# One stage for the self attention and the top-k cross attention, and scores spread by transfers in the first expert layer

## The diff under test

Three edits, whose core is shown below.

1. Self and low run in one stage, `layers2_3`. A step (a, s) takes self for batch a and low for batch s = a - 9; a runs from -2 to 86, so there are 10 steps in which DVE has only self, 54 with both, then low alone, then the router's end. Self's banks change: its k and v move to bank 4, its weighted values to bank 7; low's scores and self's share banks 0 to 3 in turn. ACT now copies self's scores to on-chip memory, POOL subtracts the maxima and spreads k for both; ACT adds the bias of k and v and writes x. The layernorm scales of low are computed by POOL for each four batches as they leave self (`low_deviations`). In low the absolute value is taken before the turn, by ACT on two halves of 616.
2. In the first expert layer the normalised scores are turned once in float32 (`turn_scores`), copied by ACT, written by SP to a small table in DRAM and read back spread over 64 partitions each, 2 MB for a group, into `wide`. The splitting in parts and the matmuls with `pick` are gone. The routing runs two groups ahead instead of one.
3. The zeros are written one transfer (1 MB) for each batch in L0_xattn (`clear_part`) and no longer in the first expert layer.

```diff
-    dve.tensor_copy(parts[:, :, 0:E], sc).then_inc(q["hi"], 1)
...
-    dve.tensor_copy(parts[:, :, 2 * E:3 * E], rest).then_inc(q["parts"], 1)
...
+                for half in range(2):
+                    sp.dma_start(wide[64 * half:64 * half + 64, u, :].rearrange("f (p n) -> f p n", n=N),
+                                 table.rearrange("(p h) n -> h p n", h=2)[half].partition_broadcast(64)) \
+                        .then_inc(q[f"wide{u}"], 16)
...
+            def turn_scores(i):
+                pe.wait_ge(q["prob"], i + 1)
+                if i >= 1:
+                    pe.wait_ge(q["scTs"], i)
+                pe.transpose(PS[0:G * E, 4, 0:S], r.sc[:, i % 2, :], m.IDENT[:, :]).then_inc(q["scT"], 1)
...
-                pe.matmul(PS[:, 4, :], pick[:, p * 128:(p + 1) * 128], r.partsT[:, u, :],
-                          start=True, stop=True).then_inc(q["up"], 1)
...
-                        dve.tensor_tensor(hid[:, v, :], gu[:, v, :], PS[:, 4, :], ALU.mult).then_inc(q["hid"], 1)
+                        dve.tensor_tensor(hid[:, v, :], gu[:, v, :], wide[:, u, p * N:(p + 1) * N], ALU.mult) \
+                            .then_inc(q["hid"], 1)
...
+                clear_part(sp, m, zero, i)
...
+    DELTA = 9
+    LAST = B + max(4, router.last + 1 - B)
...
+            for a in range(-2, DELTA + LAST):
+                step(a, a - DELTA)
...
+            def self_less_maxima(i):
+                t3 = T_s[:, i % 2, :].rearrange("p (h c) -> p h c", c=S)
+                pool.wait_ge(Z["mx"], i + 1)
+                pool.tensor_tensor(t3, t3, bcast(mx_s[:, i % 2, :], 2, S), ALU.subtract).then_inc(Z["T"], 1)
...
+            def step(a, s):
+                router.pool_first(pool, s)
+                if real(a - 2):
+                    self_bias(a - 2)
+                if real(s):
+                    low_bias(s)
+                if real(a + 1):
+                    self_cut(a + 1)
+                if real(s):
+                    low_distances(s, 0)
+                if real(a):
+                    self_less_maxima(a)
+                if a >= 6 and a % 4 == 2 and real(a - 3):
+                    low_deviations((a - 6) // 4)
+                if real(a + 1):
+                    self_spread_k(a + 1)
+                if real(s + 1):
+                    low_spread_k(s + 1)
+                if real(s):
+                    low_distances(s, 1)
+                router.pool_end(pool, s)
```

More of the change, by code:

```diff
@@ L1227 @@
 N = G * S
-ROWS = 72
 PAD = 8
@@ L1472, in down @@
             def down(i, p):
                 pe.wait_ge(q["hid"], nth_part(i, p, NP))
-                if p == 0:
-                    if past(i, 1):
-                        pe.wait_ge(q["total"], q.nth("total", i, 1))
-                last = pe.matmul(PS[:, 5, :], w2[:, p, :], hid[:, p % 2, :], start=(p == 0), stop=(p == NP - 1))
-                last.then_inc(q["down"], 1)
-            def turn_total(i, u):
-                pe.wait_ge(q["total"], q.nth("total", i))
-                pe.wait_ge(q["lt"], q.nth("lt", i, -1, NG))
+                if p == 0 and i >= 1:
+                    pe.wait_ge(q["total"], i)
@@ L1483, in turn_total @@
+                pe.matmul(PS[:, 5, :], w2[:, p, :], hid[:, p % 2, :], start=(p == 0), stop=(p == NP - 1)) \
+                    .then_inc(q["down"], 1)
+            def turn_total(i):
+                pe.wait_ge(q["total"], i + 1)
+                pe.wait_ge(q["lt"], min(i + 2, NG - 1) + 1)
                 for g in range(G):
-                    last = pe.transpose(PS[:, 7, g * D:(g + 1) * D], total[:, u, g * S:(g + 1) * S], m.IDENT[:, :])
+                    last = pe.transpose(PS[:, 7, g * D:(g + 1) * D], total[:, i % 2, g * S:(g + 1) * S], m.IDENT[:, :])
@@ L1485, in turn_total @@
                 last.then_inc(q["totalT"], 1)
[L1487 to L1488 removed]
+            for s in range(-2, NG + 1):
                 for p in range(NP):
                     if real(s, NG):
[L1491 removed]
+                        up(s, p)
                     if p == 0 and real(s - 1, NG):
@@ L2821, in layer3 @@
         hid = sb("hid", [CAP, 2, 4 * I])
-        q = Signals(ctx, nc, "e3", [
-            "coded", "meta", "in0", "in1", "in2", "in3", "xT", "xTs",
-            "up", "gate", "hid", "hidT", "hidTs", "down", "rank", "ress", "held", "sent0", "sent1", "sent2", "sent3",
-            "last", "lastin", "far", "pair", "c0", "c1", "c2", "c3", "four", "sum", "out0", "out1", "out2", "out3",
-            "loaded"])
         PS = m.PS
@@ L3245, in laid_out @@
     out["c_width_features"] = width.T
-    row, pair = np.arange(72), np.arange(8)
-    half = 2 * pair[None, :, None] + (f // 64)[None, None, :]
-    out["c_pick_pairs"] = ((row[:, None, None] % 16 == half) & (row[:, None, None] < 48)).astype(np.float32)
     for dh in (8, 16):
```

955 lines of the change are left out of this document (801 added, 154 removed), and 8 rows, old and new, of tables (L, m).

## The computation

```python
# L0_ffn: 16 experts, top 4, every expert on every token
probs = softmax(x @ gate_w.T); topk_w, topk_idx = top_k(probs, 4)
scores = (topk_w / sum(topk_w)) placed at topk_idx
act = silu(einsum('th,ehi->tei', x, w1)) * einsum('th,ehi->tei', x, w3)
out = einsum('teh,te->th', einsum('tei,eih->teh', act, w2), scores)
# L2_ffn ("self"): 8 heads of 16 over the 128 tokens, four token blocks of
# halving width, a second layernorm inside
attn = softmax(q @ k.T * scale); out = (attn @ v) @ o_w + o_b + x
# L3_xattn ("low"): 16 heads of 8 over 77 context rows, low-rank projections
scores = q @ k.T * scale
attn = softmax over the 64 largest of the 77 scores; out = (attn @ v) @ Wo + bo
# L3_ffn: 64 experts, top 4, capacity 128 per expert
```

## Baseline

| | |
|---|---|
| median of 3 runs | 3887.02 us (3886.4 to 3891.39) |
| profiled execution, device time | 3887.59 us |
| its span in the profile | 3885.8 us |
| busy: PE, DVE, ACT, POOL | 76%, 77%, 58%, 48% |
| mean granted PE clock | 0.857 of full speed |

### Its profile

The page is one execution under the profiler, slowest core; times in us unless marked ns, Lnnn a source line. Parts: engine busy times, 40 slices in busy tenths (PEclk is TensorE's granted clock), DMA queues, the critical chain, the costliest instruction groups (busy, mean ns, idle before and its releaser), DMA issues. The chain is left out here.

```text
span 3885.8 us, 78038 instructions
## 1 busy us (share of the span) xinstructions
PE 2962.6 (76%) x23501; PEld 1869.2 (48%) x23501; DVE 3009.3 (77%) x12214; ACT 2259.2 (58%) x4496; POOL 1882.8 (48%) x2125
## 2 busy tenths in 40 slices
PE   3777776899979999699399967886777677677357
PEld 1222222444447777354277655554555555555245
DVE  6999998566667787343688867886999999999456
ACT  4999998333336666243266645664666666666230
POOL 5777776000013656577344452223236666666661
PEclk9999999999989999799699989998566766666585
DMA  2000000850000000153300000000001110000037
GB/s 76 5 5 5 5 5 19 374 250 1 1 14 14 27 28 27 46 142 114 97 15 15 15 13 1 2 2 12 12 25 50 33 31 7 5 5 4 1 101 228
DMA packets 161160, 177.79 MB, mean 46 GB/s; under 512 B 71906, under 2 KB 136324, under 8 KB 153323
## 3 DMA queue, kind: packets, MB, share of 16 engines
q1 hardware_dynamic: 128108, 140.65, 11.7%
q0 software_dynamic: 23424, 27.94, 2.1%
q10 hardware_dynamic: 9216, 4.20, 0.4%
HBM read 80.48 MB, written 113.61 MB: 50 GB/s over the span
## 5 line engine op out<-in xcount | busy, mean ns | idle before, releaser
L405 PE MATMUL PS<-IDENT,a_T 128*77 128x128 f32 (+1 forms) x3584 | 588.3, 302 | 157.9 <-ACT a_Pr L556 138.6
L1062 ACT ACTIVATE l_H<-l_H 128x2048 f32<-128x2048 f32 (+2 forms) x256 | 597.4, 2711 | 2.9 <-POOL l_H L1114 2.7
L405 PEld LDWEIGHTS PS<-IDENT,a_T 128*77 128x77 f32 (+1 forms) x3584 | 464.2, 164 | 243.3 <-ACT a_Pr L556 105.5
L1114 POOL TENSOR_TENSOR l_H<-l_feat,l_text 128x4096 f32<-128x4096 f32 x64 | 450.4, 7038 | 131.4 <-PE PS L1018 130.7
L1018 PE MATMUL PS<-l_H,l_wide 128*32 128x512 f32 (+1 forms) x2560 | 332.1, 594 | 165.2 <-ACT l_H L1062 165.2
L1136 DVE TENSOR_TENSOR l_H<-PS,l_text 128x2048 f32<-128x2048 f32 (+1 forms) x192 | 411.7, 2146 | 2.1 <-ACT l_text L1089 2.1
L558 ACT ACTIVATE a_Pr<-PS 77x512 f32<-77x512 f32 (+1 forms) x640 | 374.7, 587 | 60.5 <-PE PS L405 60.5
L422 PE MATMUL PS<-a_Pr,a_vaug 77*32 77x128 f32 (+1 forms) x7168 | 306.2, 316 | 23.4 <-ACT a_OT L597 15.8
L659 POOL TENSOR_TENSOR a_T<-a_mx,a_T 128x616 f32<-128x616 f32 x128 | 155.5, 1215 | 292.7 <-DVE a_mx L725 292.7
L2676 POOL DMA_INDIRECT expert_rows<-e3r_row,e3r_rows_at x256 | 253.5, 990 | 89.4 <-issue 74.7
L109 POOL TENSOR_TENSOR RSTD<-norm_tmp,MINUS_HALF 128x24 f32<-128x24 f32 x6 | 25.1, 4189 | 553.2 <-DVE norm_tmp L102 553.2
(11 more groups left out here) (382 smaller groups left out, 7871.6 us busy)
## 6 DMA issues: line engine op xcount, KB each, us to landing
pair_rows<-e_zero SPq DMA_DIRECT2D x35, 1024.0 KB, 25.3
expert_shares<-e_zero SPq DMA_DIRECT2D x16, 1024.0 KB, 25.7
e3c_four<-expert_shares SPq DMA_DIRECT2D x64, 256.0 KB, 3.7
e_xin<-pair_rows SPq DMA_DIRECT2D x39, 264.0 KB, 3.1
e_four<-pair_shares SPq DMA_DIRECT2D x16, 512.0 KB, 4.1
e_w<-in_L_ffn_blocks SPq DMA_DIRECT2D x39, 194.0 KB, 2.5
e3x_xin<-expert_rows SPq DMA_DIRECT2D x32, 200.0 KB
expert_rows<-e_zero SPq DMA_DIRECT2D x6, 1024.0 KB, 24.8
```

What stands on the lines that cost most here:

```text
L405: last = pe.transpose(PS[0:keys, 4 + g % 2, j * S:(j + 1) * S], T[:, u, c:c + keys], m.IDENT[:, :])
L1062: act.activation(cells, cells, ACT.Tanh).then_inc(q[f"tanh{part}"], 1)
L1114: pool.tensor_tensor(H[:, a, lo * S:hi * S].rearrange("p (t f) -> p t f", f=S), bcast(feat[:, a, :], 1, hi - lo), bcast(text[:, a, lo:hi], ...
```

## A guess before measuring

The prediction took DVE to bound low, PE the first expert layer, and no engine self. Its sum was 3885.8 - 33 (expert layer) - 153 (self and low) + 4 (barriers) = 3704 us of span, time 3705, range 3652 to 3800.

## On the chip

The kernel now needs 4.2% less time.

The changed kernel takes 3726.93 us (median of 4 runs, 3723.29 to 3728.97) against 3888.8 us of the kernel before beside it (3886.4 to 3891.39). The ratio is 0.9583, 95% interval 0.9566 to 0.9599. The prediction was 3705, its range 3652 to 3800. The profiled execution took 3723.29 us with a span of 3721.5, 164.3 us shorter than before; the sum had given 3704. That execution was the fastest of the four, 3.6 us under the median, so the miss is 22 us in the median and 17.5 in the span that the sum is made of.

A forecast was written before the change was run, and what follows sets the result against it.

The forecast's parts named there:

- Expert layer: First expert layer, bound by PE: a group falls from 25.83 to 23.2 us, 42 us saved over 16 groups.
- Two routings ahead of the first `up`: Start of the first expert layer: two routings instead of one, 8.7 us each, paid once; 42 - 9 = 33 us saved.
- Zeros and spread at price 0: Zeros moved to L0_xattn change nothing; the expert layer's spread, 10 us with its write, is hidden in a 23 us group.
- The head: Start of the merged stage: 28 loads instead of ten and small steps cost 10 us more, bounds 2 and 14.
- three more barriers: Three more barriers with their resets, 1.3 us each, add 4 us to the span.
- The joint step: Self and low together, bound by DVE: 16.2 us of work plus 0.8 of waits, 17.0 us; 54 steps cost 151 us.
- The chain I had named behind `place`: POOL's `place`, about 5.2 us in one step of four, delays `self_cut`, PE, ACT, POOL and DVE; 0.8 us a step.
- The self-only steps: Steps a = 0 to 9, without top-k on DVE: a loop of 6.3 us against 5.4 before, 63 us in all.
- Coupled: Rival, chance 0.20: POOL's or ACT's order makes the joint step 18.3 to 19.5 us; 97 us more, 3802.
- tight: Rival, chance 0.20: no wait shows in the joint step, 16.2 us; 43 us less, 3662.
- half clock: Rival, chance 0.05: PE at 1.2 GHz throughout needs 22.4 us a joint step and bounds it; 292 us more, 3997.
- The port rival: DVE and POOL share a read port, so moved subtraction and spread cost DVE 2.55 us again; 138 us, 3843; counted with coupled.

The follow-up runs named there:

- experiment 5: The kernel before with only the first expert layer's part (scores spread by transfers, routing two groups ahead) and the zeros in L0_xattn; 3851.25 us, 0.9907 of before.
- experiment 6: The kernel before with only the zeros moved, one transfer for each batch of L0_xattn; 3888.33 us against 3888.97, ratio 0.9998.
- experiment 8: The changed kernel with the 2 MB of spread scores loaded three times per group, each pass behind the landing of the one before; 3970.07 us, 1.0212 of before.
- experiment 1: The changed kernel with `self_cut` put first in every POOL step, ahead of the router's work and the bias additions; 3697.89 us, 0.9517 of before.
- experiment 3: The changed kernel with four unread 128x128 identity matmuls more on PE in each step before low's first batch; 3712.48 us, 0.9544 of before.
- experiment 9: The changed kernel with both orders: `self_cut` first on POOL, normalising of heads ahead of self's maxima on DVE; 3684.06 us, 0.9472 of before.
- experiment 7: The changed kernel with the subtraction of self's maxima (1024 columns) back on DVE instead of POOL; 3794.77 us, 0.9754 of before.

## Looking back

### Why the prediction was right, and where it was off

**What bounds it.** Right: DVE in the joint stretch, PE in the expert layer.

**Expert layer.** Estimated 23.2 us a group, measured 23.21, and this is in part luck. The prediction's terms, 1.76 and 0.7 saved and 0.1 come back, give 25.83 - 2.36 = 23.5; its sum takes off 0.2 more for which it names nothing. In the trace the turn shows 0.10 us instead of 0.41 and has no wait in front of it instead of 0.81, so 1.76 + 0.31 + 0.81 = 2.88 us are gone from PE and 0.26 came back. Two routings ahead of the first `up` took 697.98 - 681.96 = 16.0 us against one of 8.7, 7.3 more where I said 9. The sum of the layer was 33 us saved; 36.3 are gone up to the end of L2_xattn, and alone it gave 37.7. The stage itself lost 34.6 us, and 33.1 in experiment 5. Its first turn of y starts 3.1 us earlier (681.96 instead of 685.10): 1.4 of that is a shorter head, which I had not counted, and 1.7 lie ahead of the stage, where the last statistics of L0_xattn start at 671.7 to 673.7 us in executions of one code.

**Zeros and spread at price 0.** Both right (experiments 6 and 8), though the spread is longer than I took: one transfer took 9.7 us and the pass of both 12.1, and the write in front of it 2.7, together 14.8 where I took 10. A group of 23.21 us hides it.

**The head.** 10 us said; measured 8.8 from the last statistics of L2_xattn to the first projection, 8.1 from the first load. The 4 us for three more barriers show in no part by themselves: the sum by places closes without them.

**The joint step.** 17.0 us said as 16.2 of work and 0.8 of waits; measured 16.83 as 15.7 and 1.1. The two errors, 0.5 too much work and 0.3 too little waiting, nearly cancel. The chain I had named behind `place` is the one that makes the waits (experiment 1). POOL is less full than I said: busy for 675.33 of 892.10 us, 76%, and 81% from 3000 to 3400, not over 90%. My 15.8 us a step had 1.3 us of waits at transfers in it, and the rest, 14.5, is 86% of 16.83; the router's part is also missing from the first joint steps. From the first to the last `select_eight`, 147.9 us more where I said 151.

**The self-only steps: the term that was mis-sized.** "A step there is a loop ... That is 6.3 us ... 10 x 6.3 = 63 us." Measured 91.8 us, 29 more. In the span, 17.5 us over the sum, this is more than the whole miss; the other terms (expert layer, head, joint steps, barriers) were together 11 us too dear and hid a part of it. The loop that I summed exists, but it is not what sets the step beyond the first two, in which there is nothing yet to normalise. Those took 6.3 and 6.6 us at 0.63 of the clock, and 5.7 each with the clock kept up (experiment 3): my 6.3, with PE's scores priced at full clock, agrees with them in part by luck. From the third step on a second loop closes over the queue orders of PE and ACT. It takes 6.7 us at full clock (experiment 9), 7.95 with DVE's maxima in it (experiment 3), and 9.6 to 10.7 in the changed kernel, where it leaves gaps on PE and PE's clock, which I had taken as full from the earlier trace rows, falls. I had looked for the longest chain through one batch's data, and not for the one that the queue orders make between batches.

**The rivals.** Coupled, tight and half clock are out for the joint step: 16.83 us, no 18.3, no 16.2, and a granted clock of 0.87 there. Half clock is what happened for a good part of the stretch where I had no rival for it. The port rival is out for the changed kernel, whose instructions on DVE are as fast as before; in experiment 7 the two engines do hold each other up, at the subtraction that the change had moved off DVE.

### What to carry to other kernels

When two stages are merged step by step, the time of a step is the longest cycle in the graph of data and queue orders together: for each engine, write down what stands ahead of the instruction that the next engine waits for, and follow it until it comes back to itself. In each engine's step put first what is ready early and waited for elsewhere (`self_cut` ahead of `place`: 21 us in the stage; the heads ahead of the maxima: 24); neither costs an instruction. A stretch in which no engine is full is worth such a look even when it is short, and its granted clock is worth one too: part of what cutting a loop gives can come from the clock.

### What the runs showed of the hardware

A 1 MB transfer of zeros lands 5.1 us after issue when one is sent for a batch. A pass of the spread costs 12.1 us from its issue to the next one's, though each of its two transfers of 1 MB takes 9.7 from issue to landing. A subtraction of 1024 float32 by broadcast maxima takes 1897 ns on POOL and 1215 on DVE while POOL is idle, but up to 3545 on DVE while POOL works, and then it also holds POOL's instruction up (1647 ns for 668). DVE's `MAX8` of 77 columns takes 224 ns with POOL at that work and without. And four small matmuls a step, which nobody reads, gave back 10.6 us up to the first `select_eight` by the clock they kept up; with both orders changed the clock was full in those steps without them, and two of them gave nothing that shows.
